# Attention and routing in eight rounds of one batch, both row scatters from one array, weights from a tanh

**Profile.** How to read it: one execution, slowest core, us unless ns; L and a number is a source line. 1 busy time by engine, 2 the same in 40 slices (tenths; PEclk the granted TensorE clock), 3 DMA queues, 4 the chain that set the end, 5 groups by cost and what they waited for, 6 DMA issues and landing times.

```text
span 712.2 us, 11290 instructions
## 1 busy us (share of the span) xinstructions
PE 522.3 (73%) x2990; PEld 422.8 (59%) x2991; DVE 332.5 (47%) x1041; ACT 279.7 (39%) x684; POOL 345.5 (49%) x367
## 2 busy tenths in 40 slices
PE   4989989989966268888827767652069999999900
PEld 2745648548555257777725556442059999999800
DVE  2246386694656424444425776562013333333336
ACT  2423344343011124434418576752024444444407
POOL 2226344573834404343354438777714555545545
PEclk9999999999989569999977866955569999999965
DMA  8699900000032212111122001111134444444175
GB/s 322 218 332 342 320 0 1 30 0 29 32 118 83 62 43 61 46 48 47 36 66 60 0 2 46 43 46 50 53 87 137 137 116 121 128 125 130 42 212 153
DMA packets 62430, 69.83 MB, mean 98 GB/s; under 512 B 7552, under 2 KB 55434, under 8 KB 61490
## 3 DMA queue, kind: packets, MB, share of 16 engines
q1 hardware_dynamic: 55442, 56.57, 25.7%
q0 software_dynamic: 6944, 12.75, 5.5%
HBM read 38.85 MB, written 32.07 MB: 100 GB/s over the span
## 4 chain that ended last, share of the span: by engine, by line
PE 53%; issue 15%; POOL 13%; DVE 9%; ACT 4%; DMA 4%; SPq 1%; POOLq 0%; DVEq 0%; ACTq 0%
PE bank L773 10%; PE bank L782 10%; PE bank L643 6%; PE bank L651 6%; PE bank L506 6%; POOL second L1595 4%; PE bank L487 4%; PE bank L590 2%; POOL x_slots L1490 2%; POOL first L1595 2%; DVE acc L817 2%; DVE prod L829 2%; PE bank L698 1%; PE bank L459 1%; PE bank L764 1%
## 5 line engine op out<-in xcount | busy, mean ns | idle before, releaser
L1544 POOL DMA_INDIRECT back<-kspec,back x120 | 117.0, 975 | 159.4 <-DVE kspec L1019 69.2
L782 PE MATMUL bank<-spec,folded 128*128 128x128 f32 x640 | 83.9, 275 | 0.0
L782 PEld LDWEIGHTS bank<-spec,folded 128*128 128x128 f32 x640 | 80.6, 192 | 2.0
L773 PE MATMUL bank<-km_b,spec 128*128 128x256 f32 x320 | 78.0, 388 | 1.1 <-ACT km_b L1404 1.1
L1164 DVE TENSOR_SCALAR kspec<-bank,gated 128x128 f32<-128x128 f32 x80 | 28.1, 351 | 102.7 <-PE bank L782 102.7
L1410 ACT ACTIVATE folded<-bank 128x512 f32<-128x512 f32 x80 | 47.8, 597 | 62.5 <-PE bank L773 62.5
L506 PE MATMUL bank<-dft,spec 128*128 128x256 f32 x256 | 61.6, 393 | 9.3 <-POOL spec L1461 9.1
L773 PEld LDWEIGHTS bank<-km_b,spec 128*128 128x128 f32 x320 | 58.8, 194 | 8.5 <-issue 0.9
L487 PE MATMUL bank<-eo,dft 128*128 128x512 f32 x128 | 59.3, 608 | 2.8 <-DVE conv L841 2.1
L506 PEld LDWEIGHTS bank<-dft,spec 128*128 128x128 f32 x256 | 49.3, 198 | 19.6 <-POOL spec L1461 10.3
L829 DVE TENSOR_TENSOR prod<-bank,kspec 128x512 f32<-128x512 f32 x64 | 39.7, 682 | 31.2 <-PE bank L487 29.4
(11 more groups left out here) (195 smaller groups left out, 966.4 us busy)
## 6 DMA issues: line engine op xcount, KB each, us to landing
second<-blank SPq DMA_DIRECT2D x1, 5280.0 KB, 22.8
first<-blank SPq DMA_DIRECT2D x1, 5280.0 KB, 38.2
gated<-first SPq DMA_DIRECT2D x40, 132.0 KB, 2.1
xs<-second SPq DMA_DIRECT2D x40, 132.0 KB, 2.2
back<-blank SPq DMA_DIRECT2D x1, 4096.0 KB, 33.5
zs<-back SPq DMA_DIRECT2D x6, 512.0 KB, 7.1
gated<-x_slots SPq DMA_DIRECT2D x40, 66.0 KB, 1.8
km_b<-in_kernel_dft SPq DMA_DIRECT2D x3, 768.0 KB, 9.6
```

The source lines that it names most:

```text
L773: ins = nc.tensor.matmul(bank[4 * a + c // 2][:, (c % 2) * 2 * P:(c % 2 + 1) * 2 * P], fc[:, u, c * P:(c + 1) * P], pairT[:, a, :], start= ...
L782: ins = nc.tensor.matmul(bank[2 + k][:, 0:D], hid1[:, a, c, k * P:(k + 1) * P], proj[:, u, c, :], start=(c == 0), stop=(c == HC - 1))
L1544: nc.gpsimd.indirect_dma_start(out=dst, out_offset=bass.IndirectOffsetOnAxis(ap=back[:, q, u:u + 1], axis=0), in_=y[:, buffer, u, :], in_o ...
```

**Timings so far.**

| what | value |
|---|---|
| time, median of 3 runs | 715.42 us (714.79 to 716.59) |
| the profiled execution | 715.23 us |
| its span in the profile | 712.2 us, 11,290 instructions |
| busy share of the span | PE 73%, PEld 59%, DVE 47%, ACT 39%, POOL 49% |
| chain of work that ended last | PE 53%, issue 15%, POOL 13%, DVE 9%, ACT 4%, DMA 4% |

**Reference program.**

```python
qkv = jnp.einsum('btd,de->bte', x, Wqkv) + bqkv
q, k, v = jnp.split(qkv, 3, axis=-1)
q = q / jnp.linalg.norm(q, axis=-1, keepdims=True)
k = k / jnp.linalg.norm(k, axis=-1, keepdims=True)
kv = jnp.sum(k * v, axis=-2, keepdims=True)
out = q * kv
return jnp.einsum('btd,de->bte', out, Wout) + bout
...
logits = xf @ w_g
topv, topi = jax.lax.top_k(logits, TOP_K)          # TOP_K = 2 of 8 experts
probs = jax.nn.softmax(full, axis=-1)              # over the two chosen
capacity = int(TOP_K * CAP_FACTOR * N / N_EXP)     # 1280 rows an expert
rank = jnp.cumsum(mask.reshape(TOP_K * N, N_EXP), axis=0).reshape(TOP_K, N, N_EXP) - 1
mask = mask * (rank < capacity)
...
h = jax.nn.gelu(jnp.einsum('ecd,edh->ech', exp_batches, c_fc), approximate=False)
exp_out = jnp.einsum('ech,ehd->ecd', h, c_proj)
out = jnp.einsum('nec,ecd->nd', cb, exp_out)
```

**Patch.** Rounds now hold one batch: eight rounds, and the steps of one batch are spread over five rounds instead of three. The sum before the second norm moves from GpSimd to VectorE, and its loads are half as large, two under way at a time. Attention products go to one bank of their own. The third norm writes straight into `res_rows`, from which both scatters read; the copy and the two `rows3` buffers are gone. A row carries two pairs of columns (row number, logit difference), and the merge picks the pair; the weight is 0.5 + 0.5 tanh(difference / 2), worked out in the expert loop.

```diff
-            for i in range(-2, GROUPS + 1):
+            for i in range(-4, B + 1):
...
-            pipeline3((1, qkv3), (0, norm3_out), (1, queries_out), (0, logits3), (1, key_values), (0, ranks3),
-                      (1, attend), (2, norm2_out), (-1, total3))
+            pipeline3((1, key_values), (2, qkv3), (0, norm3_out), (1, attend), (0, logits3), (2, queries_out),
+                      (0, ranks3), (3, norm2_out), (-1, total3))
...
-            pipeline3((0, shifts3), (1, bias3), (2, stats2), (1, inverses), (0, route3), (2, shifts2),
-                      (1, weights3), (0, place3), (1, sums3))
+            pipeline3((1, inverses), (0, shifts3), (3, shifts2), (1, weights3), (2, bias3), (1, sums3), (0, route3),
+                      (4, sums2), (4, stats2), (0, place3))
...
-            pipeline3((0, scaled3), (0, norm3_in), (1, lengths), (1, queries), (2, deviations2), (0, gates),
-                      (2, scaled2), (2, norm2_in), (0, keep3), (1, deviations3))
+            pipeline3((0, scaled3), (0, norm3_in), (2, lengths), (2, queries), (3, scaled2), (3, norm2_in),
+                      (1, deviations3), (4, deviations2))
...
-            pipeline3((2, sums2), (-1, firsts3), (1, products3), (-1, seconds3), (2, biased))
+            pipeline3((-1, firsts3), (2, products3), (-1, seconds3), (3, biased))
...
-                        in_=rows3[:, i % 2, m, :] if k == 0 else res_rows[:, i * GT + m, :],
-                        in_offset=None, bounds_check=E * CAP - 1, oob_is_err=False).then_inc(done, 16)
+                        in_=res_rows[:, n * TB + m, :],
+                        in_offset=None, bounds_check=E * CAP - 1, oob_is_err=False).then_inc(s["scat3"], 16)
...
-                    sp.wait_ge(s["y4"], (n - RING4 + 1) * 2)
+                    sp.wait_ge(s["tanh4"], n - RING4 + 1)
...
-                    nc.vector.scalar_tensor_tensor(
-                        out=rows4[:, slot, u, 0:D + 2], in0=rows4b[:, b, u, 0:D + 2],
-                        scalar=masks[:, ds(n * 2 + u, 1)], in1=rows4[:, slot, u, 0:D + 2],
-                        op0=ALU.mult, op1=ALU.add).then_inc(s["merge4"], 1)
+                    for at, other in ((slice(D, D + 2), slice(D + 2, D + 4)), (slice(0, D), slice(0, D))):
+                        ins = nc.vector.scalar_tensor_tensor(
+                            out=rows4[:, slot, u, at], in0=rows4b[:, b, u, other],
+                            scalar=masks[:, ds(n * 2 + u, 1)], in1=rows4[:, slot, u, at],
+                            op0=ALU.mult, op1=ALU.add)
+                    ins.then_inc(s["merge4"], 1)
...
-                v.wait_ge(s["merge4"], (n + 1) * 2)
+                v.wait_ge(s["tanh4"], n + 1)
+                nc.vector.tensor_scalar(gate4[:, p % RING4, :], gate4[:, p % RING4, :], 0.5, 0.5, ALU.mult, ALU.add) \
+                    .then_inc(s["share4"], 1)
+                v.wait_ge(s["share4"], n + 1)
...
+                wait(a, s["y4"], (n - RING4 + 1) * 2)
+                nc.scalar.activation(gate4[:, p % RING4, :], rows4[:, p % RING4, :, D + 1:D + 2]
+                                     .rearrange("p u a -> p (u a)"), ACT.Tanh, scale=0.5).then_inc(s["tanh4"], 1)
```

More of the change, by code:

```diff
@@ L217, in build @@
         xsum3, lnT3 = places(prod[:], [GB, TB, D], [GB, L])
[L218 to L223, removed]
+        slot_no, mask4, base3, over, pick3 = places(
+            conv[:], [E, CT], [E, CT], [2, E], [2, TB, E], [2, TB, E])
+        stats3, mv3, dev3, rstd3, shift, shift3, norms, lg3, lg2, eq3, eqr3, best3, top3, posf3, gate4 = places(
             v_sb[:], [GB, TB, 6], [GB, TB, 2], [GB, TB], [GB, TB], [GB, TB], [GB, TB],
-            [GB, TB, 2], [GT], [GT, E])
-        pos3 = sb("pos3", [P, 2, 2, GT], I32)
+            [GB, TB, 2], [TB, E], [TB, E], [TB, E], [TB, E], [TB], [2, TB], [2, TB], [RING4, 2])
+        hot3 = hot[:, 0].rearrange("p t e -> p (t e)").rearrange("p (k t e) -> p k t e", k=2, e=E)
+        code3 = [res_rows[:, :, D + 2 * k:D + 2 * k + 1] for k in range(2)]
+        pos3 = sb("pos3", [P, B, 2, TB], I32)
         norms_of = {"1": (xsum, stats, mv, dev, rstd), "2": (xsum, stats, mv, dev, rstd),
@@ L238, in build @@
         out_sb = back0_sb
-        kv_sums = [bank[2 - b][:, 3 * D:3 * D + 1] for b in range(GB)]
-        share3 = [rows3[:, par, :, D + 1:D + 2].rearrange("p t a -> p (t a)") for par in range(2)]
+        kv_sums = bank[4][:, 0:1]
         def blocks(engine, turns, size, turn):
@@ L252, in pipeline3 @@
         def pipeline3(*stages):
-            for i in range(-2, GROUPS + 1):
+            for i in range(-4, B + 1):
                 for ahead, stage in stages:
-                    if 0 <= i + ahead < GROUPS:
+                    if 0 <= i + ahead < B:
                         stage(i + ahead)
@@ L404, in _ @@
             back0_v = back0.rearrange("(t p) d -> p t d", p=P)
[L406 to L411, removed]
+            for n in range(B):
+                name = ("ld_back0a", "ld_back0b")[n % 2]
+                if n >= 2:
+                    sp.wait_ge(s[name], n // 2 * 16)
+                sp.dma_start(back0_sb[:, n * TB:(n + 1) * TB, :], back0_v[:, n * TB:(n + 1) * TB, :]) \
+                    .then_inc(s[name], 16)
             def rows_in4(n):
@@ L680, in transposes @@
                 ins.then_inc(done, 1)
[L682 to L698, removed]
-                                     start=True, stop=True).then_inc(s["qkv"], 1)
@@ L701, in queries_out @@
[L701 to L738, removed]
+            def norm2_out(n):
+                pe.wait_ge(s["ln2"], n + 1)
+                wait(pe, s["q_out"], n - 1)
+                transposes(bank[6 + n % 2], lambda k: x2[:, n % 2, k, :], s["xt_t2"])
@@ new lines, in qkv3, with queries_out @@
+            def qkv3(n):
+                pe.wait_ge(s["xt2"], n + 1)
+                for k in range(TB):
+                    m = n * TB + k
+                    wait(pe, s["qkv_b"], m - 2)
+                    nc.tensor.matmul(bank[m % 3][:, 0:3 * D], lnT[:, n % 2, k * P:(k + 1) * P], wqkv[:],
+                                     start=True, stop=True).then_inc(s["qkv"], 1)
+            def queries_out(n):
+                pe.wait_ge(s["qkv_b"], (n + 1) * TB)
+                transposes(bank[6 + n % 2], lambda k: qkv[:, n % 2, k, 0:D], s["q_t"])
@@ new lines, in key_values, with attend @@
+            def key_values(n):
+                pe.wait_ge(s["key_value"], n + 1)
+                pe.wait_ge(s["norm_inv"], n + 1)
+                wait(pe, s["res3"], n)
+                for k in range(TB):
+                    ins = nc.tensor.matmul(kv_sums, kv_rows[:, n % 2, k, :], norms[:, n % 2, k, 1:2],
+                                           start=(k == 0), stop=(k == TB - 1))
+                ins.then_inc(s["kv_sum"], 1)
+            def attend(n):
+                pe.wait_ge(s["wkv"], n + 1)
+                pe.wait_ge(s["q_out"], n + 1)
+                for k in range(TB):
+                    ins = nc.tensor.matmul(bank[4][:, k * P:(k + 1) * P], qT[:, n % 2, k * P:(k + 1) * P],
+                                           wkv[:, n % 2, :], start=True, stop=True)
+                ins.then_inc(s["attn"], 1)
@@ L739, in logits3, with norm3_out @@
+            def norm3_out(n):
+                pe.wait_ge(s["ln3"], n + 1)
+                wait(pe, s["xt3"], n)
+                transposes(bank[5], lambda k: res[:, n * TB + k, :], s["xt_t3"])
+            def logits3(n):
+                pe.wait_ge(s["xt3"], n + 1)
+                wait(pe, s["slot3"], n)
+                for k in range(TB):
+                    ins = nc.tensor.matmul(bank[3][:, k * E:(k + 1) * E], lnT3[:, n % 2, k * P:(k + 1) * P], gate1[:],
                                            start=True, stop=True)
@@ L740, in logits3, with ranks3 @@
                 ins.then_inc(s["logits3"], 1)
-            def ranks3(i):
-                pe.wait_ge(s["onehot3"], (i + 1) * 2)
+            def ranks3(n):
+                pe.wait_ge(s["onehot3"], (n + 1) * 2)
                 for k in range(2):
-                    ins = ranks(bank[3][:, (k + 1) * GT * E:(k + 2) * GT * E], hot[:, k], cum[:, k, :])
+                    flat = bank[3][:, (k + 1) * TB * E:(k + 2) * TB * E]
+                    nc.tensor.matmul(flat, tri[:], hot3[:, k].rearrange("p t e -> p (t e)"), start=True, stop=True)
+                    for t in range(TB - 1):
+                        nc.tensor.matmul(flat[:, (t + 1) * E:], ones[:],
+                                         hot3[:, k, t, :].unsqueeze(1).to_broadcast([P, TB - 1 - t, E]),
+                                         start=False, stop=True, skip_group_check=True)
+                    ins = nc.tensor.matmul(flat, ones[:], cum[:, k, :].unsqueeze(1).to_broadcast([P, TB, E]),
+                                           start=False, stop=True, skip_group_check=True)
@@ L746, in ranks3, with total3 @@
                 ins.then_inc(s["rank3"], 1)
-            def total3(i):
-                if i == GROUPS - 1:
```

(234 more changed lines are left out.)

73 lines of the change are left out of this document (14 added, 59 removed).

**Effect.** Run time went up by 2.4%.

The kernel became slower: 733.28 us (732.74 to 736.22, 4 runs) against 715.11 us of the kernel before (714.19 to 716.59, 4 runs) beside it. The ratio is 1.0237, with a 95% interval of 1.0173 to 1.0301. The profiled execution took 732.84 us; its span is 731.1 us, against 712.2.

The account below looks back on a forecast made before the run. The prediction took GpSimd's scatters to set the attention-and-routing stage's end, with VectorE limiting the gain. An earlier first scatter and rounds of 13 to 15 us put the last scatter 13 us earlier: 715.4 - 13 = 702 us, range 694 to 712.

Parts of the forecast that it names:

- What bounds the stage: Attention-and-routing stage: GpSimd's 64 row scatters, 1.275 us each, 81.6 us in all, set its end.
- First scatter near 408 us: Attention-and-routing stage: routing of the first batch done near 408 us, some 18 us earlier, waiting for one batch, not two.
- the 18 us: Start of the scatters: how much earlier the first batch's routing would be done, against a first scatter at 426.36 us.
- Rounds of 13 to 15 us: Attention-and-routing stage: round length expected from VectorE's work, against 12.7 us for GpSimd.
- 10.4 us a batch plus some 3: VectorE's work in the stage: 10.4 us a batch, plus about 0.7 for the moved sum and 2 for routing.
- the 504 forecast: End of the attention-and-routing stage: last scatter at about 504 us, 13 us earlier; scatters alone would give 501 us.
- The expert loop: Loop after the stage: stays with TensorE, busy 40.00 of 40 us; Tanh and three small VectorE operations fit into idle time.
- The way to slower that the prediction named: Expert loop: Tanh needing another table than Gelu, two 1.28 us loads in each of 40 turns; chance of slower 0.08.
- its 735 us: Whole kernel: time expected near 735 us if Tanh and Gelu needed different tables in the expert loop.
- The four Exp table loads: ScalarE in the attention-and-routing stage: four table loads of 1.28 us each would go.

**Why the prediction failed.**

The prediction was 702 us and a gain; the kernel took 733.28 us, 18.2 us more than before. The main cause: spreading one batch over five rounds (six with its scatters) closed a loop through two engines that both run their lists in order. In the kernel before, VectorE took the reciprocals of a batch's lengths in the round that made the lengths. In the changed kernel they stood at the head of its next round, behind the positions of an earlier batch, and TensorE's key-value product, and with it the qkv products behind it, waited for them. The rounds of the first batches took 17.7 to 19.2 us, and in the one of 18.2 us no engine was busy over 12.9. With that one step moved into the round before, the kernel took 712.01 us, 21 us less.

Point by point:

- What bounds the stage: GpSimd's 64 scatters, 1.275 us each, bounded the kernel before and were rightly read. In the changed kernel they bounded nothing in the first rounds: GpSimd was busy 10.4 of 18.2 us and paused 2.9 to 4.9 us ahead of each of the first five batches.
- First scatter near 408 us: it came at 415.98, so the 18 us were 10.4. With the reciprocals moved it came at 412.27. What the other 4 us are was not isolated.
- Rounds of 13 to 15 us: this is the step that failed, and it turned the sign. It took VectorE's busy time, 10.4 us a batch plus some 3, for the length of a round. That busy time came out near the 12.9 us measured, but by luck: the 10.4 counts 5.3 us (0.7 a batch) that lie before the stage, between 350 and 365 us, and the 12.9 holds 1.8 us of a collision that was not priced. With GpSimd's addition moved VectorE was busy 11.0 us a round. What was missing is the waiting: VectorE idled 4.3 us a round for TensorE, a wait that the order of the lists makes. A sum of busy times is a lower bound; whether it is reached is decided by the loop from a step back to itself in the next round. With the reciprocals moved, which opens the loop, the rounds were 14.1 us, and the last scatter still ended at 512.7 us, not at the 504 forecast.
- Not priced at all: TensorE's clock. The changed kernel's rounds were granted 0.69 of full speed, a like stretch of the kernel before 0.76, and the qkv product took 847 ns in the median for 486 before. Matmuls that nobody reads, put into the waits, took 15 us off the changed kernel although the loop stayed closed; with the reciprocals moved they brought nothing that can be told (711.06 us), though a collision had come back. As far as these runs show, the low clock cost time while the loop was closed, and the two shares overlap.
- Not priced either: the collision of a VectorE routing operation with GpSimd's addition, 2.03 us for 0.19 in the round shown, and 1.2 to 2.0 us once in each of five rounds. With that addition moved alone the kernel took 726.23 us, 7 us less. The three shares do not add, as each shortens the same chain and shifts the others: the addition and the reciprocals moved together gave 712.3 us.
- The expert loop: the Tanh took 0.21 us a turn, without a table load, and TensorE stayed busy 40.00 of 40 us, as forecast. The way to slower that the prediction named, table loads at each turn, did not occur; that its 735 us lie near the measured time is chance.
- The four Exp table loads went, as forecast, and no gain from it shows: ScalarE was busy 7.8 us of an 18.2 us round.

**What to carry to other kernels.**

When a software pipeline is cut into smaller and more rounds, list for each step what it waits for and where its producer stands in its engine's list: a step placed one round later than its data allow can close a loop, and then the loop's length, not the busiest engine's work, is the round. Put a cheap step that another engine waits for into the round in which its input is made. In the trace the sign is an engine that pauses for a step whose own inputs were long ready.

**What the runs showed of the hardware.**

- A VectorE operation that met a GpSimd tensor operation lasted until that one ended: a routing operation (L1090), whose two inputs lie in SBUF, ran from 464.80 to 466.83 us, GpSimd's addition to 466.77. Beside GpSimd's product at 459.20 us, VectorE's sum after the attention (L1069), which reads one of its tensors from PSUM, kept its 1.13 us for four. The Trainium skill, "GPSIMD Engine Reference", section "1. Specifications", says that GpSimd's interfaces to SBUF are shared with VectorE and collide with VectorE instructions that run in a two-port mode or have two SBUF inputs; for two inputs the trace agrees, with 2.03 us for 0.19. An operation with one input was held too: with the reciprocals moved, a cast took 1.77 us for 0.17 beside the addition. In which mode it ran no run shows. The long operations start ahead of the addition in the records, L1090 by 0.68 us; why is not shown.
- Work that nobody reads made a kernel faster: 22 matmuls a round, 733.28 to 718.1 us. The changed kernel's rounds were granted 0.69 of full speed with TensorE idle 8 of 18 us. The Trainium skill, "TensorE: Matmul & The Clock Gate", Part 1, gives two levels, 1.2 GHz for an idle and 2.4 GHz for a busy array; the 847 and 486 ns of one product, a ratio of 1.74, fit two levels.
